# Graph network, first layers: where the build keeps its columns, and who adds the own rows

**Profile.** One profiled execution on the slowest core, in us unless ns is written; L12 is line 12 of the kernel. 1 busy time (PEld: TensorE's weight loads), 2 busy tenths in 40 slices (PEclk: granted clock), 3 DMA queues, 4 the chain that ended last, 5 costly groups with the idle time before them and its releaser, 6 DMA issues. The chain is left out here.

```text
span 2416.6 us, 36771 instructions
## 1 busy us (share of the span) xinstructions
PE 2063.5 (85%) x12595; PEld 1673.2 (69%) x12596; DVE 1585.8 (66%) x3700; ACT 1164.8 (48%) x3031; POOL 770.7 (32%) x848
## 2 busy tenths in 40 slices
PE   5999999899999998887877777777777777776799
PEld 4999999754546457886766767776766667664445
DVE  5999999700000005998688989898989898973200
ACT  4999999600000005884454545554545454543400
POOL 3000000000000000000477777777777777750000
PEclk7999999999999998998999989899999998987799
DMA  4456555797887955552445454545454545440586
GB/s 109 106 162 174 147 137 141 222 324 243 315 278 263 317 185 96 116 117 42 147 140 166 139 167 140 166 139 167 139 167 140 166 141 165 143 127 28 191 300 199
DMA packets 450144, 409.11 MB, mean 169 GB/s; under 512 B 185866, under 2 KB 359796, under 8 KB 449946
## 3 DMA queue, kind: packets, MB, share of 16 engines
q1 hardware_dynamic: 406132, 298.75, 41.2%
q0 software_dynamic: 38656, 106.27, 14.6%
q10 hardware_dynamic: 5158, 1.61, 0.3%
HBM read 275.48 MB, written 110.58 MB: 160 GB/s over the span
## 5 line engine op out<-in xcount | busy, mean ns | idle before, releaser
L1647 POOL DMA_INDIRECT l_kv_rows<-rows_kv,src_i x784 | 742.8, 947 | 265.7 <-issue 217.2
L1848 PE MATMUL psum<-w_onehot,w_lo_weighted 128*128 128x225 f32 (+4 forms) x1960 | 368.2, 338 | 30.2 <-DVE w_onehot L1742 29.9
L1848 PEld LDWEIGHTS psum<-w_onehot,w_lo_weighted 128*128 128x128 f32 x1960 | 343.3, 205 | 55.2 <-DVE w_onehot L1742 48.1
L748 PE MATMUL psum<-w_onehot,w_lo_weighted 128*128 128x225 f32 (+4 forms) x1960 | 340.8, 320 | 4.6 <-DVE w_onehot L721 4.6
L1094 PE MATMUL psum<-l_dense_in,l_h_rows 128*128 128x512 f32 (+2 forms) x870 | 340.8, 538 | 0.0
L1742 DVE TENSOR_SCALAR w_onehot<-psum,blk_key 128x225 f32<-128x225 f32 (+4 forms) x980 | 337.7, 386 | 0.0
L748 PEld LDWEIGHTS psum<-w_onehot,w_lo_weighted 128*128 128x128 f32 x1960 | 320.3, 191 | 8.2 <-DVE w_onehot L721 4.7
L1683 ACT ACTIVATE w_lo_weighted<-w_lo,blk_w 128x128 f32<-128x128 bf16 x980 | 307.4, 392 | 0.0
L1832 PE MATMUL psum<-l_messages_exps,l_onehot 128*64 128x136 f32 x1568 | 208.7, 287 | 114.5 <-DVE l_messages_exps L1799 114.3
L1138 DVE TENSOR_TENSOR l_layer_out<-psum,dinv_bcast 128x512 f32<-128x512 f32 (+2 forms) x21 | 13.1, 624 | 413.9 <-PE psum L1094 391.2
L1832 PEld LDWEIGHTS psum<-l_messages_exps,l_onehot 128*64 128x64 f32 x1568 | 183.8, 140 | 129.1 <-DVE l_messages_exps L1799 127.3
(11 more groups left out here) (287 smaller groups left out, 2729.7 us busy)
## 6 DMA issues: line engine op xcount, KB each, us to landing
l_dense_in<-dense_w SPq DMA_DIRECT2D x87, 1280.0 KB, 6.6
dense_w<-w_columns SPq DMA_DIRECT2D x25, 1600.0 KB, 8.6
dense_w<-w_columns SPq DMA_DIRECT2D x12, 3200.0 KB, 12.6
counts<-w_count_columns SPq DMA_DIRECT2D x25, 800.0 KB, 5.2
l_dense_in<-dense_w SPq DMA_DIRECT2D x18, 960.0 KB, 5.0
l_dense_in_early<-dense_w SPq DMA_DIRECT2D x13, 1280.0 KB, 6.6
l_kv_rows<-rows_kv,src_i POOLq DMA_INDIRECT x784
l_dense_in<-dense_w SPq DMA_DIRECT2D x17, 452.5 KB, 3.4
```

Source lines behind the costliest of these rows:

```text
L748: last = nc.tensor.matmul(A_PS[p % 2][:, j % 2, a:a + n], LW[:, k, t, :], OH[:, k, o:o + n], start=(t == 0), stop=(t == TB - 1), skip_grou ...
L1647: pool.indirect_dma_start(out=KV[:, k, t, :], out_offset=None, in_=t_kv, in_offset=bass.IndirectOffsetOnAxis(ap=srcI[:, g, t:t + 1], axis= ...
L1848: last = nc.tensor.matmul(B_PS[j % 2][:, a:a + n], BLW[:, j % SL, t, :], BOH[:, j % SL, o:o + n], start=(t == 0), stop=(t == TB - 1), skip ...
```

**Timings so far.**

| what | value |
|---|---|
| measured time, median of 2 runs | 2419.65 us (2418.92 to 2420.38) |
| the profiled execution's own time | 2418.34 us |
| its span | 2416.6 us |
| TensorE matmul busy | 2063.5 us (85% of the span) |
| VectorE busy | 1585.8 us (66%) |
| ScalarE busy | 1164.8 us (48%) |
| GpSimd busy | 770.7 us (32%) |
| dense matmuls of the three layers (L1094) | 340.8 us |
| last store of dense columns: start, time of its issue | 462.05 us, 5.55 us |
| last store of counts: start, time of its issue | 467.71 us, 3.12 us |

**Computes.**

```python
def _gcn_norm(edge_index, edge_weight, num_nodes):
    loops = jnp.arange(num_nodes, dtype=edge_index.dtype)
    row = jnp.concatenate([edge_index[0], loops])
    col = jnp.concatenate([edge_index[1], loops])
    w = jnp.concatenate([edge_weight, jnp.ones((num_nodes,), edge_weight.dtype)])
    deg = jax.ops.segment_sum(w, col, num_segments=num_nodes)
    dinv = jnp.where(deg > 0, jax.lax.rsqrt(deg), 0.0)
    return (row, col, dinv[row] * w * dinv[col])

def _gcn_conv(x, row, col, norm, W, b):
    h = x @ W
    return jax.ops.segment_sum(norm[:, None] * h[row], col, num_segments=x.shape[0]) + b

row, col, norm = _gcn_norm(edge_index, edge_weight, n)
h = jax.nn.relu(_gcn_conv(x, row, col, norm, W0, b0))
h = jax.nn.relu(_gcn_conv(h, row, col, norm, W1, b1))
return _gcn_conv(h, row, col, norm, W2, b2)
```

**Modification.** Five things change.

1. The six slots of the ring are one buffer that lives through build and layers. The build's two column buffers lie in slots 1 to 5 (group 11's in slots 1 to 3, group 12's in slots 3 to 5), and the small tiles of the setup in it too.
2. Near the build's end the store of group 11 is cut in two halves. When they have landed, parts 1 and 2 are loaded, ahead of the last store of counts, and the build ends without a wait for its last stores. The rest of the ring is loaded after the barrier behind a wait for the last store of columns.
3. Own rows: GpSimd adds the identity to the loaded part in the ring, for all parts but those of the first chunk of the first layer, where the identity matmul stays.
4. The inverse degree over all partitions is computed where the degrees lie, by VectorE and ScalarE chunk by chunk, and TensorE spreads nothing.
5. The round counts are read into registers at the build's end on each engine and kept.

```diff
         big_ps = ctx.enter_context(nc.psum_tensor("psum", [P, 8, 512], F32))
         ps = [big_ps[:, i, :] for i in range(8)]
 
+        held = {}
+
+        def hold_counts(eng):
+            held[eng.engine] = (eng.value_load(rounds_i[0:1, 0:1], min_val=1, max_val=MAX_ROUNDS),
+                                eng.value_load(rounds_i[0:1, 2:3], min_val=1, max_val=MAX_ROUNDS + 1))
+
         def reg_rounds(eng):
-            return eng.value_load(rounds_i[0:1, 0:1], min_val=1, max_val=MAX_ROUNDS)
+            return held[eng.engine][0]
 
         def reg_general(eng):
-            return eng.value_load(rounds_i[0:1, 2:3], min_val=1, max_val=MAX_ROUNDS + 1)
+            return held[eng.engine][1]
 
         def chunk(t, c):
             return t[:, c * CH:(c + 1) * CH]
...
         DC, SC, MASK = (sb(f"l0_{s}", [P, NB]) for s in ("dinv", "row_scale", "has_degree"))
         WC = sb("blk_w", [P, TB, NBK])
 
-        RING, EARLY = 6, 1
-        RGA, RGB = sb("l0_dense_in_early", [P, EARLY, HS, CW]), None
+        RING, EARLY = 6, 3
+        RG0 = sb("l0_dense_in", [P, RING, HS, CW])
         r_ld = [nc.alloc_semaphore(name=f"l0_part_in{k}") for k in range(RING)]
         parts = [(c0, w, k) for c0, w in STREAM for k in range(NSL)]
 
         def slot(u):
-            u %= RING
-            return RGA[:, u, :, :] if u < EARLY else RGB[:, u - EARLY, :, :]
+            return RG0[:, u % RING, :, :]
 
         def load_part(sp, u):
             c0, w, k = parts[u % len(parts)]
...
             glt = sb("search_less", [HB, 2, SRL])
             gcnt = sb("search_count", [HB, 2])
             ptrf, ptri = sb("block_ptr", [HB, 2]), sb("block_ptr_i", [HB, 2], I32)
-            c_dst, c_src = sb("c_dst", [HB, 2, CAP], I32), sb("c_src", [HB, 2, CAP], I32)
-            c_w, c_n, c_w3 = sb("c_w", [HB, 2, CAP]), sb("c_n", [HB, 2, CAP]), sb("c_w3", [HB, 2, CAP])
-            c_dl, c_hi, c_lo = sb("c_dl", [HB, 2, CAP]), sb("c_hi", [HB, 2, CAP]), sb("c_lo", [HB, 2, CAP])
-            c_hii, c_loi = sb("c_hi_i", [HB, 2, CAP], I32), sb("c_lo_i", [HB, 2, CAP], I32)
+            blocks_of_ring = [RG0[0:HB, :, :, :].rearrange("p r s c -> p (r s c)")[:, 2 * CAP * i:2 * CAP * (i + 1)]
+                              for i in range(12)]
+            c_dst, c_src, c_hii, c_loi = (v.bitcast(I32).rearrange("p (a c) -> p a c", a=2) for v in blocks_of_ring[0:4])
+            c_w, c_n, c_w3, c_dl, c_hi, c_lo = (v.rearrange("p (a c) -> p a c", a=2) for v in blocks_of_ring[4:10])
             wlo, whi = sb("win_lo", [HB, 2, TB]), sb("win_hi", [HB, 2, TB])
             cov, cov2 = sb("covered", [HB, 2, CAP]), sb("covered2", [HB, 2, CAP])
             covs, cov_a = sb("covered_sum", [HB, 1]), sb("covered_sums", [HB, 2])
...
 
 
         counts_stored = [nc.alloc_semaphore(name=f"counts_stored{k}") for k in range(2)]
+        dense_stored = [nc.alloc_semaphore(name=f"dense_stored{k}") for k in range(2)]
 
         def build(name, weights, dense, counting):
 
...
             with stage():
                 OH = sb(f"{name}_onehot", [P, SL, OW])
                 LW = sb(f"{name}_lo_weighted", [P, SL, TB, P])
-                AS = sb(f"{name}_columns", [P, 2, NB, 16 * BLK])
+                AS = RG0[:, 1:RING, :, :].rearrange("p r s c -> p (r s c)").rearrange("p (a h c) -> p a h c", a=2, h=NB)
                 s_oh, s_mm = sem(f"{name}_onehots"), sem(f"{name}_multiplied")
                 s_zero, s_none = sem(f"{name}_zeroed"), sem(f"{name}_none_stored")
                 s_ev = sem(f"{name}_read")
-                s_st = pair(f"{name}_stored")
+                s_st = dense_stored
                 LB = sb(f"{name}_lo", [P, SL, TB, P], BF16)
                 s_lb, s_lw = sem(f"{name}_lo_ready"), sem(f"{name}_lo_weighted")
                 s_cev = s_cst = None
...
                             dve.wait_ge(d_set, 1)
                             dve.wait_ge(s_none, 16)
                             fr_dve(dve)
+                        hold_counts(dve)
 
                     @block.tensor
                     def _(pe):
...
                             last.then_inc(s_mm, 1)
                         if counting:
                             fr_rows(pe)
+                        hold_counts(pe)
 
                     @block.scalar
                     def _(act):
...
                             if j % 16 == 0 and g >= 2:
                                 act.wait_ge(s_st[g % 2], 16 * (g // 2))
                             at = j % 16 * BLK
-                            nc.scalar.copy(AS[:, g % 2, :, at:at + 2 * BLK].rearrange("p h (two d) -> p h two d", two=2),
+                            nc.scalar.copy(AS[:, (g + 1) % 2, :, at:at + 2 * BLK].rearrange("p h (two d) -> p h two d", two=2),
                                            A_PS[p % 2].rearrange("p two (d h) -> p h two d", h=NB)).then_inc(s_ev, 1)
                         if counting:
                             fr_act(act)
+                        hold_counts(act)
 
                     @block.gpsimd
                     def _(pool):
...
                         if counting:
                             pool.wait_ge(s_cst[0], 16 * 12)
                             nc.gpsimd.memset(CS[:, 0, :, used:8 * BLK], 0.0).then_inc(s_zero, 1)
+                        hold_counts(pool)
 
                     @block.sync
                     def _(sp):
...
                                 store_counts(2 * g - 1)
                             if counting and g < len(spans) - 1:
                                 store_counts(2 * g)
-                            sp.wait_ge(s_ev, (16 * g + m) // 2)
-                            w = m * BLK
-                            sp.dma_start(dense[:, :, 16 * BLK * g:16 * BLK * g + w], AS[:, g % 2, :, 0:w]).then_inc(s_st[g % 2], 16)
+                            for first, upto in [(0, 8), (8, 16)] if g == len(spans) - 2 else [(0, m)]:
+                                sp.wait_ge(s_ev, (16 * g + upto) // 2)
+                                sp.dma_start(dense[:, :, BLK * (16 * g + first):BLK * (16 * g + upto)],
+                                             AS[:, (g + 1) % 2, :, BLK * first:BLK * upto]).then_inc(s_st[g % 2], 16)
                             if counting and g == 3:
 
                                 sp.wait_ge(s_st[0], 16)
                                 sp.wait_ge(s_st[1], 16)
                                 load_part(sp, 0).then_inc(r_ld[0], 16)
-                        if counting:
-                            store_counts(NB - 1)
-                        sp.wait_ge(s_st[0], 16 * ((len(spans) + 1) // 2))
-                        sp.wait_ge(s_st[1], 16 * (len(spans) // 2))
+                        sp.wait_ge(s_st[1], 16 * 7)
+                        for u in range(1, EARLY):
+                            load_part(sp, u).then_inc(r_ld[u], 16)
+                        store_counts(NB - 1)
+                        hold_counts(sp)
                 retire()
 
         build("w", WC, A_w, True)
...
                 with pool.If(R > 1):
                     nc.gpsimd.memset(GW[:], 0.0).then_inc(g_clr, 1)
                     nc.gpsimd.memset(GN[:], 0.0).then_inc(g_clr, 1)
+                    pool.wait_ge(over, 1)
 
             def sp_part(sp):
                 R = reg_general(sp)
...
         with stage():
             HT = H0T
             relc = sb("dst_rel_round_l0", [P, NG, TILES])
-            RGB = sb("l0_dense_in", [P, RING - EARLY, HS, CW])
+            T1 = sb("l0_layer_out", [P, 2, CW])
             def load_first(sp, again=None):
 
+                if not again:
+                    sp.wait_ge(dense_stored[0], 16 * 7)
                 for u in range(0 if again else EARLY, RING):
                     load_part(sp, u).then_inc(again or r_ld[u], 16)
                 if again:
...
             def first_loaded(sp):
                 for u in range(RING):
                     sp.wait_ge(r_ld[u], 16)
+                sp.wait_ge(counts_stored[0], 16 * 13)
+                sp.wait_ge(counts_stored[1], 16 * 12)
 
             g_pool, g_sp, g_act, g_dve, g_pe = general("gen_w", A_w, False, True, load_first, first_loaded)
             live.extend(r_ld)
-            T1 = sb("l0_layer_out", [P, 2, CW])
-            sp_pe, sp_act = (sem(f"deg_{s}") for s in ("spread", "copied"))
+            live.extend(dense_stored)
+            dg_set, dg_root, dg_inv = (sem(f"deg_{s}") for s in ("bounded", "root", "inverse"))
             r_used, l_ev, l_h, l_hr, l_hc = (
                 sem(f"l0_{s}") for s in ("part_used", "scaled", "h_ready", "rows_made", "rows_copied"))
             NCH = len(CHUNKS)
+            l_own = sem("l0_own_added")
+
+            def own_blocks(u):
+
+                c0, w, k = parts[u % len(parts)]
+                return [h for h in range(HS * k, HS * k + HS) if c0 <= h * P < c0 + w] if u >= NSL else []
+
+            own_upto = list(accumulate(len(own_blocks(u)) for u in range(3 * len(parts))))
+
             with nc.Block() as block:
                 @block.gpsimd
```

(43 more changed lines are left out.)

**Forecast.** TensorE was taken to bound the dense layers, with slack in the stream (DMA share 0.82). Savings of 5.7 + 15 + 1.5 + 1 = 23 us gave 2397 us, range 2390 to 2405.

**Effect.** New time over old: 0.987, so faster.

The changed kernel takes 2388.27 us (median of 2 runs, 2386.58 to 2389.96), against 2419.65 us; the ratio is 0.987 with a 95% interval of 0.9828 to 0.9913. The forecast was 2397 with a range down to 2390. The profiled execution took 2389.96 us, its span is 2388.2 us, 28.4 us less than the 2416.6 before.

What follows compares the result with a forecast made beforehand.

Steps and rivals of the forecast that it cites:

- main term: In the three dense layers, 476 to about 905 us: TensorE work taken out comes off almost one for one, 20.7 us.
- 1.5 us at the build's end: After the build's barrier: the load of the register, some part of the 1.7 us from 474.11 to 475.80, goes.
- 1 us in later stages: In stages after the layers: 1 us less, for the same saved register loads as at the build's end.
- the own rows: In the dense layers: 71 of 75 identity matmul blocks leave TensorE at 0.21 us each, 15 us less.
- the spreading: In the middle of the first chunk: the 50 TensorE matmuls that spread the inverse degree go, 5.7 us less.
- The work moved to other engines: In the layers: VectorE's and ScalarE's inverse degree and GpSimd's adds are done before TensorE needs them, adding no time.
- VectorE's inverse degree: Square root and reciprocal on 3,125 broadcast columns: about 33 us with neighbours, ready before the second layer's rows, 43 us in.
- the forecast's worst case: In the layers: adds between landing and use hold up the matmuls, 0.6 us each, 43 us lost against 23 gained, 2440 us.
- the feared wait of each matmul for its add: In the layers: GpSimd's adds sit between landing and use, so matmuls wait for each; 71 x 0.6 = 43 us lost.
- the barrier hardly moves: At the build's end: stores are no longer awaited, but two loads go ahead of the last store of counts on that queue.
- the register read: After the build's barrier: its load, some part of 1.7 us, goes; counted as 1.5 us less.

**Why the prediction was wrong in its range and right in its main term.**

The change was forecast at 2397 us, 23 us less, with a range of 2390 to 2405; measured were 2388.27 us against 2419.65, 31.4 us less, and 28.4 us less between the two profiled spans. The sum was 20.7 us of TensorE work in the layers, 1.5 us at the build's end and 1 us in later stages.

**The main cause is TensorE work taken out of the three dense layers, and that term was right.** They became 21.2 us shorter, 429.6 to 408.4 us; 20.7 were forecast. With the own rows (the 1 on the diagonal) put back as identity matmuls the layers took 424.1 us, 15.75 more (15 forecast), and the kernel 2403.63 us. With the inverse degree spread by TensorE again they took 413.2 us, 4.8 more; another 0.8 us was a shorter stretch at half clock at the start of that run, so the spreading cost about 5.6 us (5.7 forecast). The argument was that TensorE is busy for all 140 us of a window in mid-stream while the DMA share is 0.82. It held: the stream sped up, the share rose to 0.86, and TensorE stayed busy throughout.

**The work moved to other engines stayed off the path, as forecast.** VectorE's inverse degree let the first scaling begin 35.4 us after the first dense matmul (33 us of work forecast, 43 us until TensorE wants the result for the next layer's rows). GpSimd's 71 adds take about 0.47 us each (the forecast's worst case assumed 0.6 us, without a row for it), and the dense matmuls idle nowhere but at their start, so the feared wait of each matmul for its add did not come.

**The step that failed is the build's end: "the barrier hardly moves", with 1.5 us to win there and all of it from the register read.** From the table load that marks the end of the build to the first dense matmul it took 13.75 us before and 9.95 after: 3.8 us. The forecast set the dropped wait for the stores against two added loads, and left the cut of the 3.2 MB store into two halves out of the sum. That cut was the gain. With it, half of the store left 16 us earlier, into 16 us in which the DMA engines had been half idle and then idle (shares of 0.52 and 0.00), and the 800 KB store behind it was issued in 1.9 us and not in 5.55. The kernel before with only this halved store reached 9.96 us, the full 3.8 us in this stretch; the changed kernel with one whole store went back to 13.54 us. The time of the whole kernel does not size this: the halved store alone gave 2415.9 us against 2415.29, with an interval from 4.6 us less to 1.7 us more, and the changed kernel with one whole store took 2398.23 us, 10 us more than with two halves, of which 3.6 us lie in this stretch.

The Trainium skill, "Perfetto Trace Analysis", section "DMA Instruction — HWDGE (DVE, Sync)", says that the profiled time of such an instruction covers the wait for the descriptor generator and the generation, and not the movement of the data. The trace agrees in that issue and landing differ: 5.55 us for the issue of the 800 KB store, 10.7 us to its landing.

**The register read was credited with a gain and cost time at the build's end.** Held counts shorten the way from barrier to first matmul to 0.6 us from 1.4 us, but the two reads on SyncE ahead of the barrier lengthen the way to it by 1.7 us. With the counts read at every use again, the first dense matmul came after 9.05 us and not 9.95. The 1 us forecast for later stages did not show either: that run's rest took 1507.1 us, that of the changed kernel 1508.4. The other two edits at the build's end, the dropped wait and the two early loads, gave together the 0.9 us that the held counts took back (9.96 us with the halved store alone, 9.05 with all but the held counts), and the wait is about half of it: with the wait put back the stretch was 10.40 us and not 9.95. The early loads were never taken out alone. In the kernel before, with one early part, TensorE did not idle between first and second part, so it did not need them there.

**The rest of the miss can't be put down to the change.** Of the profile's 5.2 us beyond the forecast, 2.3 are the build's end and 0.5 the layers. With the build's end right the forecast would have been 2395 us, still inside its range, so the failed step alone did not carry the result out of it. 0.6 us ahead of the build's end and 1.8 us behind the layers are in stretches that wander in runs with the same code there: the first build matmul starts between 58.3 and 62.3 us, and what lies behind the layers takes 1505.2 to 1511.6 us. The medians add 3 us to the profile's difference (31.4 against 28.4); with two runs on each side the interval of the ratio allows 21 to 42 us less, and the forecast's 23 us lie inside it. Later runs of the kernel before had medians of 2417.7 us (nine runs) and 2415.3 us (thirteen), 29 and 27 us above the changed kernel. What of this last part is the change's stays open.

**What to carry to other kernels.**

Where one engine is busy without a gap at full clock and the transfers have slack, as here with a DMA share of 0.82, work taken from it can be summed up instruction by instruction: 20.7 us were summed and 21.2 us came. Small adds can go to an idle engine that runs behind prefetched loads. Ahead of a barrier, look at how long the last transfers take to issue and at whether the DMA engines stand idle shortly before. If a large transfer waits for all of its data through idle time, as here for 8 us, try to send its first half earlier. Reads of registers moved "off the path" in front of a barrier are on it if the engine that arrives last makes them; here they cost 1.7 us ahead of the barrier and gave 0.8 us behind it.

**What the runs showed of the hardware.**

- The issue of one and the same 800 KB store took 5.55 and 5.45 us on SyncE behind a whole 3.2 MB store, and 1.91 to 1.97 us where that store had been halved.
- An add of 128x128 f32 on GpSimd took 0.47 us on average. A two-input operation of that shape on VectorE took 0.29 us in the setup, so GpSimd was 1.6 times slower. The Trainium skill, "GPSIMD Engine Reference", section "When to use GPSIMD", puts it at about twice for two inputs; at this small size the trace has somewhat less.
- A reciprocal of 512 f32 elements a partition took 3.35 us on VectorE, 6.5 ns an element, where a multiplication of the same shape took 0.69 us.
- In the first 10 us of the layers, after a gap of 5.9 us, TensorE's mean granted clock was 0.72 in the changed kernel and 0.79 in the run with the degree spread by TensorE. The same first three row blocks took 6.12 and 5.36 us, so equal code differed by 0.8 us through the clock alone.
- Reading two counts into registers on SyncE lengthened the way to the barrier by 1.7 us.
- Stretches with the same code differed by up to 6.4 us in 1,510 from one profiled execution to another, so an effect of 3.8 us was plain in its own stretch and could not be read from the time of the kernel.
